# Ten columns a round in the edge sort's spread, one VectorE operation per payload plane, and expert outputs added by scatter

**Profiler page.** The page is one execution under the profiler, slowest core; times in us unless marked ns, Lnnn a source line. Parts: engine busy times, 40 slices in busy tenths (PEclk is TensorE's granted clock), DMA queues, the critical chain, the costliest instruction groups (busy, mean ns, idle before and its releaser), DMA issues. The chain is left out here.

```text
span 4103.3 us, 81563 instructions
## 1 busy us (share of the span) xinstructions
PE 2908.1 (71%) x14287; PEld 1865.6 (45%) x14288; DVE 2481.6 (60%) x6562; ACT 1739.7 (42%) x3970; POOL 1807.3 (44%) x1837
## 2 busy tenths in 40 slices
PE   3479977777667777767777655555699998299950
PEld 3221134333334333344344333434477777299950
DVE  5479988777777777778777711111355554944431
ACT  1005544555534555534555455555322222166630
POOL 1200035666655666656666666666300000333336
PEclk9679989999989999989999955555699996599975
DMA  6000035666655666656666666666411112222235
GB/s 216 19 0 0 0 98 155 180 180 180 180 143 160 181 181 181 181 142 165 182 181 181 174 184 182 182 183 182 117 55 56 51 56 68 92 83 84 85 110 175
DMA packets 213956, 534.11 MB, mean 130 GB/s; under 512 B 34967, under 2 KB 91215, under 8 KB 213772
## 3 DMA queue, kind: packets, MB, share of 16 engines
q0 software_dynamic: 136768, 444.23, 40.2%
q1 hardware_dynamic: 77132, 89.25, 6.7%
HBM read 486.50 MB, written 46.82 MB: 130 GB/s over the span
## 5 line engine op out<-in xcount | busy, mean ns | idle before, releaser
L977 POOL DMA_INDIRECT rows<-split_rows,other x1568 | 1514.3, 966 | 1205.6 <-SPq L949 605.4
L1137 PE MATMUL gps<-rows,hot 128*128 x1952 | 748.4, 395 | 702.6 <-SPq L941 381.0
L1003 ACT ACTIVATE apart<-ramp,minus 128x128 f32<-128x128 f32 x1952 | 676.9, 394 | 1176.4 <-PE gps L1139 1164.1
L1137 PEld LDWEIGHTS gps<-rows,hot 128*128 128x128 f32 x1952 | 448.2, 230 | 1092.2 <-issue 1091.9
L1085 DVE TENSOR_TENSOR acc<-acc,gps 128x258 f32 x976 | 412.7, 423 | 822.6 <-PE gps L1139 798.0
L711 PE MATMUL e_pp<-e_to_tile,e_to_slot 125*128 125x488 f16 x3200 | 870.9, 387 | 26.0 <-DVE e_to_tile L636 11.4
L629 DVE SCALAR_TENSOR_TENSOR e_to_slot<-ramp,e_colsum,e_parts 125x256 f16<-125x256 f16 x1600 | 753.6, 475 | 2.4 <-DVE e_before L619 1.9
L1139 PE MATMUL gps<-rows,hot 128*128 x1952 | 623.8, 331 | 0.0
L636 DVE TENSOR_SCALAR e_to_tile<-ramp,e_before 125x488 f16<-125x488 f16 x1500 | 530.7, 354 | 0.0
L1007 ACT ACTIVATE hot<-apart,g_one 128x256 fp32r<-128x256 f32 x976 | 495.8, 508 | 31.6
L1139 PEld LDWEIGHTS gps<-rows,hot 128*128 128x128 f32 x1952 | 461.6, 236 | 2.5
(11 more groups left out here) (331 smaller groups left out, 4172.1 us busy)
## 6 DMA issues: line engine op xcount, KB each, us to landing
rows<-split_rows,other POOLq DMA_INDIRECT x1568
y_rows<-y SPq DMA_DIRECT2D x56, 256.0 KB, 2.2
split_rows<-both SPq DMA_DIRECT2D x49, 257.0 KB, 3.1
uparts<-split_rows SPq DMA_DIRECT2D x49, 257.0 KB, 2.7
raw<-in_w_dram SPq DMA_DIRECT2D x16, 512.0 KB, 4.4
x_rows<-ux SPq DMA_DIRECT2D x49, 128.0 KB, 1.7
x_rows<-x SPq DMA_DIRECT2D x49, 128.0 KB, 1.7
cx<-x_rows SPq DMA_DIRECT2D x7, 896.0 KB, 6.1
```

Source lines behind the costliest of these rows:

```text
L977: nc.gpsimd.indirect_dma_start(out=rows[:, at:at + SPLIT].bitcast(F32), out_offset=None, in_=A.split_dram[:, :], in_offset=bass.IndirectOf ...
L1003: last = nc.scalar.activation(apart[:, q % 2, g, :], T.ramp32[:, :], ACT.Square, bias=minus[:, ch % 2, bass.ds(t, 1)])
L1137: nc.tensor.matmul(ps[:, q % 2, 0:ACOLS], w, rows[:, bass.ds(at + g * SPLIT, ACOLS)], start=g == 0, stop=False)
```

**Old kernel.**

| what | value |
|---|---|
| median of three runs | 4110.17 us (4109.84 to 4114.09) |
| the profiled execution | 4105.1 us, span 4103.3 us |
| mean granted TensorE clock | 0.841 |
| PE busy | 2908.1 us (71%) |
| DVE busy | 2481.6 us (60%) |
| ACT busy | 1739.7 us (42%) |
| POOL busy | 1807.3 us (44%) |
| edge gathers, first to last issue | 550.9 to 2919.6 us |

**Task.**

```python
def _srgnn_conv(x, W, b, src, dst, num_nodes):
    xl = x @ W.T + b
    agg = segment_sum(xl[src], dst, num_segments=num_nodes)
    cnt = segment_sum(ones, dst, num_segments=num_nodes)
    return agg / maximum(cnt, 1.0)[:, None]
...
xn = _layernorm(x)
x = x + gnn(xn, edge_index) + mix(xn)            # gnn: conv over (src, dst) and over (dst, src), then gates
x = x + ffn(_layernorm(x))                       # ffn: sum of the two chosen experts' outputs
...
_, idx = top_k(xf @ Wg + bg, 2)
y = einsum('teh,ehd->ted', gelu(einsum('td,edh->teh', xf, W1) + b1), W2) + b2
out = einsum('ted,te->td', y, mask)
```

**Modification.** The edge sort's payload columns are 32-bit values in the buffers of slot and tile numbers, made after the merging pass instead of before the counting; the pair of planes is written by two operations of 128 elements instead of one of 256. The ring of one-hots has five places instead of four, a round spreads ten columns instead of eight (40 rounds instead of 50), and in the first sort ScalarE makes the "to_tile" of every fifth column instead of every fourth. SyncE signals arrival and release of each unit in turn, without the lag of two units between them. The experts' outputs are no longer stored and gathered again: GpSimd scatters them, with addition, onto the token rows in DRAM, rows of unused slots onto spare rows; and the last stage is a copy from DRAM to DRAM in four transfers on two queues.

```diff
+        if payload32:
+            self.parts32 = [t[:, :].bitcast(F32) for t in (self.slot_i, self.tile_i)]
+        else:
+            self.parts16 = sb("parts16", [P, cols, 2], F16)
+            self.part0, self.part1 = self.parts16[:, :, 0], self.parts16[:, :, 1]
...
+    def spread(self, ch, g, n, k):
+
+        nc, R, T = self.nc, self.R, self.T
+        m = R.parts
+        self.dve.wait_ge(R.hot_used, g + (ch * R.n_group + 1))
+        e = bass.ds(g, 1)
+        for q in range(2):
+            last = nc.vector.tensor_scalar(R.to_slot[0:m, k, 0, q, :], T.ramp16[0:m, 0:P], R.low[0:m, e],
+                                           R.parts32[q][0:m, e], ALU.is_equal, ALU.mult)
+        if ch or k not in R.helpers:
+            last = nc.vector.tensor_scalar(R.to_tile[0:m, k, 0, :], T.ramp16[0:m, 0:R.tiles], R.col[0:m, e],
+                                           None, ALU.is_equal)
+        last.then_inc(R.hots, 1)
+
...
-ACT_SLOT = 3
-R_RING = 4
+ACT_SLOT = 4
+R_RING = 5
+PER_ROUND = 2 * R_RING
 COUNT_ROUNDS = -(-NBLK // (BINS_COUNTED * RING))
 MERGE_ROUNDS = -(-NBLK // (BINS_MERGED * RING))
-SPREAD_ROUNDS = CC // (UNIT * RING)
+SPREAD_ROUNDS = CC // PER_ROUND
 SORT_ROUNDS = COUNT_ROUNDS + 1 + MERGE_ROUNDS + SPREAD_ROUNDS
-assert CC == SPREAD_ROUNDS * UNIT * RING and SORT_ROUNDS < ROUNDS and RING == 4
+assert CC == SPREAD_ROUNDS * PER_ROUND and SORT_ROUNDS < ROUNDS and RING == 4
...
-    a = loop(a, SPREAD_ROUNDS, lambda u, q, g: steps.spread(ch, u * UNIT + g, 1, (q * UNIT + g) % R_RING))
+
+    def spread(u, q, g):
+        step = q * UNIT + g
+        for j in range(step * PER_ROUND // (UNIT * RING), (step + 1) * PER_ROUND // (UNIT * RING)):
+            steps.spread(ch, ((u - q) >> 2) * PER_ROUND + j, 1, j % R_RING)
+    a = loop(a, SPREAD_ROUNDS, spread)
...
-            LAG = 2
-
-            def arrived(m, q):
-                sp.wait_ge(got[q], (m - q) * (UNIT * 16 // RING) + UNIT * 16)
-                sp.sem_inc(landed, 1)
-
-            def release(ch, m):
-                _, v = nc.values_load_multi_w_load_instructions(
-                    last_visit[0:1, ch % 2, bass.ds(m, 1)], engines=(mybir.EngineType.SP,),
+
+            def one_round(ch, i, start):
+                _, last = nc.values_load_multi_w_load_instructions(
+                    last_visit[0:1, ch % 2, bass.ds(i * RING, RING)], engines=(mybir.EngineType.SP,),
                     min_val=1, max_val=NCH * VISITS + RING,
                     skip_runtime_bounds_check_because="the table's values are counts of visits")
-                sp.wait_ge(pe_done, v[0] & 1023)
-                sp.sem_inc(free, 1)
+                for q in range(RING):
+                    sp.wait_ge(got[q], (i * RING + start) * (UNIT * 16 // RING) + UNIT * 16)
+                    sp.sem_inc(landed, 1)
+                    sp.wait_ge(pe_done, last[q] & 1023)
+                    sp.sem_inc(free, 1)
             for ch in range(NCH):
                 sp.wait_ge(decoded, ch + 1)
-                for q in range(RING):
-                    arrived(ch * UNITS + q, q)
-                    if q >= LAG:
-                        release(ch, q - LAG)
-                with sp.Fori(1, UNITS // RING) as i:
-                    for q in range(RING):
-                        arrived(i * RING + (ch * UNITS + q), q)
-                        release(ch, i * RING + (q - LAG))
-                for m in range(UNITS - LAG, UNITS):
-                    release(ch, m)
+                with sp.Fori(0, UNITS // RING) as i:
+                    one_round(ch, i, ch * UNITS)
...
-                count, merge, slots, spread = sort.count, sort.merge, sort.slots, sort.spread
+                count, merge, spread = sort.count, sort.merge, sort.spread
+
+                @staticmethod
+                def slots(ch):
+
+
+                    sort.slots(ch)
+                    e, u = ends[0:EP, (ch % CHUNKS) * CC:(ch % CHUNKS + 1) * CC], R.pos[0:EP, :].bitcast(I32)
+                    part0, part1 = (t[0:EP, :] for t in R.parts32)
+                    v = part1.bitcast(I32)
+                    if ch < CHUNKS:
+                        c.after(dve, nc.vector.tensor_scalar(u, e, KEYBITS, (1 << LOW) - 1, ALU.arith_shift_right, ALU.bitwise_and))
+                        c.after(dve, nc.vector.tensor_copy(part0, u))
+                        c.after(dve, nc.vector.tensor_scalar(u, e, P - 1, 2, ALU.bitwise_and, ALU.logical_shift_left))
+                        c.after(dve, nc.vector.tensor_scalar(v, e, KEYBITS + LOW, None, ALU.arith_shift_right))
+                        c.after(dve, nc.vector.tensor_tensor(u, u, v, ALU.bitwise_or))
+                    else:
+                        c.after(dve, nc.vector.tensor_scalar(u, e, (1 << LOW) - 1, None, ALU.bitwise_and))
+                        c.after(dve, nc.vector.tensor_copy(part0, u))
+                        c.after(dve, nc.vector.tensor_scalar(u, e, LOW, (1 << KEYBITS - LOW + 7) - 1, ALU.arith_shift_right, ALU.bitwise_and))
+                    c.after(dve, nc.vector.tensor_scalar(part1, u, 4.0 * P, None, ALU.add))
...
+            c.after(dve, nc.vector.tensor_scalar(low_part[:, :], flat[:, :], float(NBLK * P), -float(NBLK * P),
+                                                 ALU.is_gt, ALU.mult))
+            c.after(dve, nc.vector.tensor_tensor(flat[:, :], flat[:, :], low_part[:, :], ALU.add))
+            c.after(dve, nc.vector.tensor_scalar(T.tokens[:, 0:XTILES], flat[:, :], 1.0, 0.0, ALU.subtract, ALU.max))
+
+            c.after(dve, nc.vector.tensor_copy(low_part[:, :], spare[:, :]))
+            c.after(dve, nc.vector.scalar_tensor_tensor(out=low_part[:, :], in0=flat[:, :], scalar=0.0, in1=low_part[:, :],
+                                                        op0=ALU.is_equal, op1=ALU.mult))
+            c.after(dve, nc.vector.scalar_tensor_tensor(out=T.home[:, 0:XTILES], in0=flat[:, :], scalar=1.0,
+                                                        in1=low_part[:, :], op0=ALU.subtract, op1=ALU.add))
...
-        @block.sync
-        def _(sp):
-            def store(t, k):
-                sp.wait_ge(y_ok, t + 3)
-                sp.dma_start(A.y_dram[bass.ds(t * COLS, COLS), :].rearrange("(g p) f -> p g f", p=P),
-                             y[:, k, :, :]).then_inc(y_out[k], 16)
-            pairs(XPAIRS, sp, store)
-            for k in range(2):
-                sp.wait_ge(y_out[k], 16 * (XPAIRS // 2))
-
         @block.gpsimd
         def _(pool):
-            with pool.Fori(0, ROUNDS) as i:
-                for q in range(RING):
-                    t = i * RING + q
-                    T.gate_pool.wait(pool, idx_ok, t + 1)
-                    T.gate_pool.wait(pool, tx, t + 1)
-                    for g in range(XPAIR):
-                        nc.gpsimd.indirect_dma_start(
-                            out=rows[:, q, g, :], out_offset=None, in_=A.x2_dram[:, :],
-                            in_offset=bass.IndirectOffsetOnAxis(ap=idx_st[:, q, g:g + 1], axis=0)).then_inc(got[q], 16)
+            def gather(t, q):
+                T.gate_pool.wait(pool, idx_ok, t + 1)
+                T.gate_pool.wait(pool, tx, t + 1)
+                for g in range(XPAIR):
+                    nc.gpsimd.indirect_dma_start(
+                        out=rows[:, q, g, :], out_offset=None, in_=A.x2_dram[:, :],
+                        in_offset=bass.IndirectOffsetOnAxis(ap=idx_st[:, q, g:g + 1], axis=0)).then_inc(got[q], 16)
+
+            def landed(t, q):
+
+                return (t - 1 - (q - 1) % 2) * (8 * XPAIR) + 16 * XPAIR
+
+            def scatter(t, q):
+                T.gate_pool.wait(pool, home_ok, t + 1)
+                T.gate_pool.wait(pool, y_ok, t + 3)
+                if behind(t, 1):
+                    T.gate_pool.wait(pool, y_out[(q - 1) % 2], landed(t, q))
+                for g in range(XPAIR):
+                    nc.gpsimd.indirect_dma_start(
+                        out=A.x1_dram[:, :], out_offset=bass.IndirectOffsetOnAxis(ap=home_st[:, q, g:g + 1], axis=0),
+                        in_=y[:, q % 2, g, :], in_offset=None, compute_op=ALU.add).then_inc(y_out[q % 2], 16)
+            skewed(pool, (gather, 0), (scatter, RING + 1))
+            for k in range(2):
+                pool.wait_ge(y_out[k], 16 * XPAIR * (XPAIRS // 2))
...
+            def stage_home(t, q):
+                if behind(t, RING):
+                    act.wait_ge(y_out[q % 2], (t - q % 2 - (RING - 2)) * (8 * XPAIR))
+                nc.scalar.copy(home_st[:, q, :], T.home[:, bass.ds(t * XPAIR, XPAIR)]).then_inc(home_ok, 1)
+            skewed(act, (split_x, 0), (stage_high, 0), (gelu, 1), (stage_home, 1))
...
-        NG = 7
-        yy = sb("cy", [P, 2, 2, NG, D])
-        x1 = sb("cx1", [P, 2, NG, D])
+        NG = 4
         block = ctx.enter_context(nc.Block())
-        sum_ok, done = s("c_sum"), s("c_done")
-        got, x_in, out_ok = ([s(f"c_{n}{k}") for k in range(2)] for n in ("got", "xin", "out"))
-        rounds = NBLK // NG
-
-        @block.gpsimd
```

(89 more changed lines are left out.)

12 lines of the change are left out of this document (3 added, 9 removed).

**Predicted.** Taking the unhidden first sort on VectorE, late-released edge gathers and the tail as setting the end, it summed 4110 - 25 - 194 - 100 = 3791; with gathers perhaps partly DMA-limited, likeliest 3815 us, range 3730 to 3950.

**Effect.** The kernel now needs 3.7% less time.

The changed kernel takes 3957.16 us (median; 3955.17 to 3959.46) against 4110.01 us for the kernel before on the same chip: a ratio of 0.9628, 95% interval 0.9611 to 0.9644, 153 us less. The profiled execution has a span of 3953.4 us at a mean granted TensorE clock of 0.846 (before: 4103.3 us at 0.841).

What follows compares the result with a forecast made beforehand.

Steps and rivals of the forecast that it cites:

- The release paces the gathers, and a unit falls from 2.9 us to what GpSimd can issue: Edge gathers: freeing buffers when TensorE is done cuts a unit to about 2.6 us, 59 us in the last chunk.
- release and earlier sort end together: Gathers of the four edge chunks: 59 us in the last and 135 in the three before, sum 194.
- The first sort gains 25 us, at 0.16 us for a 128-wide operation: First edge sort on VectorE: five columns take 2.64 us, so 400 columns fall from 236 us to 211.
- Ten columns a round nearly fill VectorE, but the sort ends ten rounds earlier, so the next chunk's indices are ready in time: 45 us a chunk: Three edge chunks beside a sort: some 45 us less each, 135 together.
- The next chunk's indices come too late, and an earlier end of the sort mends that: Boundaries after the first three edge chunks: indices ready in time, within the 45 us claimed for each chunk.
- The tail gives 100 us and the scatters fit beside the experts: Program end: 152 us become 52, last scatter and copy; scattering expected to fit beside the experts' TensorE work.
- The strongest way to a slower end: Gathers and experts: later landing news adds 0.8 us to 784 units, scatters stretch experts; about 4250 us, slower 0.04.
- where I had counted 40: Final DRAM copy of 6.4 MB: 35 us at 182 GB/s, with 5 to start it.

**Why the prediction was wrong.**

The prediction was 3815 us in a range of 3730 to 3950, by a sum of 3791; measured were 3957 us. The direction was right, and so was the source of the gain, the late release. The size was not: 153 us less instead of 295 (4110 - 3815).

The main cause of the measured outcome is the release. SyncE used to free a gather buffer only when two later units had landed; now it frees it as soon as TensorE is done with it. Put into the old kernel alone, the new release took it from 4095 to 3885 us, 210 us less. (The same edit also made SyncE load the count it waits for once in four units instead of for each, 0.41 us a time; lag and load were not run apart.) The new tail gains another 60 to 70 us. The spread of ten columns a round works against both: the whole change without it takes 3826 us, about 117 less than with it, 24 in the first sort and the rest in the three chunks that have a sort beside them.

Point by point:

- *The release paces the gathers, and a unit falls from 2.9 us to what GpSimd can issue.* Right, and for the last chunk a little small. There gathers start every 1.26 us, at 209 GB/s instead of 182. I gave the unit 2.6 us, and it takes 2.5; the chunk gained 72 us where I had 59. I read the waits as 0.68 to 0.80 us, but 0.30 of each stands before every gather, waited for or not, so 0.38 to 0.50 could be won. With the release alone the whole kernel took 210 us less, all of it in the gathers; I had 194 for release and earlier sort end together. That those two figures are close is luck: of mine, 135 stood on the earlier end of the sort, which has no part in that kernel.

- *The first sort gains 25 us, at 0.16 us for a 128-wide operation.* Wrong in sign, and a step that failed. The operations start 0.22 us apart, so the pair costs 0.44 to 0.46 us instead of the 0.40 of the one it replaces, and the sort took 25 us more: 50 us off. I took the time to shrink with the width; it hardly does: 488 columns cost 0.26 us, 128 cost 0.22. With one 256-wide operation in the same round, 21.5 us came back. The Trainium skill, "VectorE: DVE Perf Modes", section on the TRN2 errata, has VectorE pay a fixed extra latency in each instruction, so that many small tiles pay it many times. The trace agrees in kind. By that page's formula of 58 cycles and the width over the mode's factor, a 128-wide operation in the fourfold mode would be an estimated 0.09 us, less than the 0.16 I counted. The same section says that this row comes out too low and puts the fixed term near 150 cycles, which would make it an estimated 0.19 us. The measured 0.22 us decides.

- *Ten columns a round nearly fill VectorE, but the sort ends ten rounds earlier, so the next chunk's indices are ready in time: 45 us a chunk.* This is the step that failed most. The three chunks gained 14, 15 and 6 us, 35 together where I had 135. The faster release does reach chunks with a sort beside them, for which my sum has no term of its own: with the release alone and eight columns, they take 550 to 558 us instead of 599 to 603. The ten columns a round take most of that back, and the earlier end of the sort gives nothing. Beside the spread of ten columns the gathers stay at 182 GB/s (180 before the change), with VectorE busy 187 of 200 us; with eight columns and the same release they reach 201. A round has 4 visits, in which a unit of two gathers is used up 196 times in 244, so 4 * 196/244 * 2 = 6.43 gathers; then by the 139 and 153 gathers in 200 us it takes 9.25 us with ten columns and 8.41 with eight. The rounds freed at the end go no faster than GpSimd issues, 239 gathers in 300 us or 8.07 us a round. Of a chunk's 61 rounds, 51 lie behind the merging: 40 * 9.25 + 11 * 8.07 = 459 us against 50 * 8.41 + 8.07 = 429, an estimated 30 us a chunk, where 32 to 38 were measured between the two kernels. The columns of the sort are the same; packed into fewer rounds they slow those, and the time left over in the others can't be used. With one wide operation instead of two narrow ones, but ten columns a round, 37 of the 117 us came back and 80 did not. Ring of five, ten columns and later payload were not run apart; the arithmetic speaks for the columns.

- *The next chunk's indices come too late, and an earlier end of the sort mends that.* Wrong in what it is worth. Before, GpSimd stood still 7.4 us in front of the second chunk, 4.9 to 7.4 us at each of the three boundaries, so there was never 45 us to win there. The earlier indices did shrink this gap (to 1.6 us with the new spread alone), but one as long opened where the sort now ends, inside the chunk. With the new spread alone the kernel took 30 us more, 25 of them in the first sort, so the gathers gained nothing. In the changed kernel GpSimd's longest wait for a buffer beside the first chunk, 9.5 us, comes at the end of the spread (1073 to 1083 us), and in the first rounds of the next sort (1180 to 1240 us) there are 34 gathers in 60 us, as many as in the kernel before. The slow gathers stand beside the sort's own closing, counting and merging steps, which delay the visits wherever they are put. That these steps are the cause I read from where the gaps stand; no run took them out.

- *The tail gives 100 us and the scatters fit beside the experts.* The first half was right, a little small: from the last output to the end 150.3 us became 37.1. The second was wrong: the experts' stage went from 361 to 405 us. An adding scatter holds GpSimd 1.7 to 2.3 us, against the 1.0 of a gather, and my forecast put nothing for it; so two gathers and two scatters take about 7.2 us a pair of tiles (404.8 us for 56), beyond the 6.4 of the stage before, in which TensorE was busy without a gap. With scatters that only overwrite, an operation took 1.0 us and the stage 361 us. The tail is worth about 70 us, not 100: 113 less 44 by its stages, 72 when the old tail was put back into the changed kernel, 59 between two kernels that have the new release and the old spread and differ in the tail alone.

- *The strongest way to a slower end: TensorE hears of a landed unit only after the one before is freed, 0.8 us on each of 784 units, and the scatters stretch the experts, 4250 us.* The 4250 does not follow from its terms: 784 * 0.8 = 627 us on top of 3815 would be over 4440. The stretched experts came, 44 us. The late news did not show: without a sort beside them the gathers run at GpSimd's own pace, and with the new release alone GpSimd waited for SyncE only 3.4 us of 200 in the last chunk.

The misses add up: 50 us in the first sort (a loss of 25 for a gain of 25), 87 in the gathers (107 for 194: 13 more in the last chunk, 100 less in the other three), 30 in the tail (70 for 100); 3791 + 167 = 3958 us. The upper end of the range, 159 us above the sum, had room for any two of these misses, not for all three at once.

**What to carry to other kernels.**

Before you pack a helper's work into fewer rounds of a loop, ask what sets the rounds that become free: if that is a fixed pace (here GpSimd issuing gathers), the packed rounds can lose what the free ones can't win back. When a ring of buffers is refilled late, look at who frees a buffer, on what event, and what it does in between; a wait of 0.7 us in each period of 2.9, of which 0.3 stands there anyway, was worth 5% of the whole time. Time a narrow operation by the starts of two that follow each other before you split a wide one in two.

**What the runs showed of the hardware that was not expected.**

- A VectorE operation of 125x128 16-bit elements, with two column operands addressed by registers, started 0.22 us after the last one; one of 125x488 with one such operand took 0.26 us. Whether the floor is the datapath's or the sequencer's (which ran, for every two such operations, register instructions of 57 to 82 and of 40 ns at the same line) was not tried.
- An indirect DMA that adds into DRAM took GpSimd a median of 1.69 us against 0.99 for the same scatter without the addition. The mean busy share of the DMA engines in the experts' stage was 0.46 with the addition at 73 GB/s, and 0.26 without it at 85 GB/s. Each pair of scatters also waits for the pair before. On that, the Trainium skill, "DMA: Bandwidth & Descriptors", section "Rules for kernel authors", says that an accumulating DMA reads its destination and writes it later with nothing holding the bytes in between, so one waits for the earlier one's semaphore. No run here took that wait away; with scatters that only overwrite it was kept, and the experts took 361 us.
- The copy of 6.4 MB from DRAM to DRAM, in four transfers on two queues, was issued at 3931 us and the span ended at 3953.4: 22 us, 290 GB/s, where I had counted 40.
